# Sparse experts with the tokens as stationary operand, fp32 turns of the inner rows, and early filling of empty places

### What does this kernel compute?

```python
def _L0_ffn_ref(x, sw1, sw2, sw3, ew1, ew2, ew3, wr):
    E, K = (8, 2)
    H = DIM * 4 // 3                      # 341
    shared = silu(x @ sw1.T) * (x @ sw3.T) @ sw2.T
    probs = softmax(x @ wr.T, axis=-1)
    top_p, top_i = top_k(probs, K)
    top_p = top_p / sum(top_p, axis=-1, keepdims=True)
    gates = sum(one_hot(top_i, E) * top_p[..., None], axis=-2)
    u = einsum('bsd,ehd->bseh', x, ew1)
    v = einsum('bsd,ehd->bseh', x, ew3)
    eo = einsum('bseh,edh->bsed', silu(u) * v, ew2)
    return shared + einsum('bsed,bse->bsd', eo, gates)
```

### What does the change do?

Seven things are changed in one step. (1) The tokens become the stationary operand and the weights move: 12 matmuls of 341 columns where there were 36 of 128, and no padding of the inner width from 341 to 384 in them. (2) The inner values then have the tokens on the partitions; three fp32 transposes on TensorE (`flip`) turn them into `ht`, from which the high and low part are taken. The products run two blocks ahead instead of one. (3) The weights are packed and loaded in three pieces for each expert (682, 682 and 768 columns). (4) The empty rows are written by nine plain DMAs over all regions, issued by ScalarE at the start of attention 0; the nine indirect issues are gone. (5) The second scatter starts in two halves, each behind its half of the first, and GpSimd writes the second choice's fields. (6) The split of weights is shared out anew over GpSimd's and VectorE's lists, and the routing's steps come earlier. (7) The eight loads of results go to eight places at once, in place of two buffers.

```diff
+PIECES = ((0, 2 * HID0), (2 * HID0, 2 * HID0), (4 * HID0, HT * D))
+FILLS = [(r * REGION // P, min((r + 1) * REGION // P, (E0 * REGION + P) // P)) for r in range(E0 + 1)]
...
-    POOL_TILES = (2, 5, 8, 11, 14)
+    POOL_TILES = (2, 3, 4, 6)
...
-        tx = [ph.ps(f"tx{i}", [P, 512]) for i in range(2)]
-        rp = tx[0]
+        ht = ph.ps("ht", [P, 512])
+        rp = ph.ps("tx", [P, 512])
+        tx = rp[:].bitcast(F16)
...
                 for b in range(B):
                     for r in range(2):
-                        if b:
-                            sp.wait_ge(m[f"z_add{r}"], b)
-                        sp.dma_start(zb[:, r], src[:, r, b]).then_inc(m[f"z_in{r}"], 16)
+                        sp.dma_start(chosen(r, b), src[:, r, b]).then_inc(z_in[r][b], 16)
...
-                pool.wait_ge(m["r_zero"], 1)
-                for e in range(E0 + 1):
-                    pool.indirect_dma_start(xs_dram, bass.IndirectOffsetOnAxis(zidx[:, e:e + 1], 0), zsrc[:],
-                                            None).then_inc(m["scatz"], 16)
                 pool.wait_ge(m["r_idx1"], 1)
-                pool.wait_ge(m["r_meta1"], 1)
-                for t in range(TILES):
-                    pool.indirect_dma_start(xs_dram, bass.IndirectOffsetOnAxis(idx[:, 1, t:t + 1], 0), xrow[:, t],
-                                            None).then_inc(m["scat1"], 16)
+                for half in range(2):
+                    some = slice(half * 8, half * 8 + 8)
+                    pool.wait_ge(m[f"scat{half}"], 8 * TILES)
+                    pool.tensor_copy(xrow[:, some, D:D + 1], ztab[:, 1, some].unsqueeze(2)).then_inc(m["r_meta1"], 1)
...
-                    for dst, col in ((up, 0), (vp, KC * P)):
-                        for h in range(HT):
-                            for kc in range(KC):
-                                last = three(dst[i % 2][:, h * P:(h + 1) * P], lambda p: wcol(p, h, col + kc * P, P),
-                                             lambda p: xt[:, p, kc, e * P:(e + 1) * P] if kind == "s" else
-                                             xb[:, e % 3, p * KC + kc],
-                                             h == 0 and kc == 0, h == HT - 1 and kc == KC - 1)
+                    for dst, col in ((up, 0), (vp, HID0)):
+                        for kc in range(KC):
+                            for n, (p, q) in enumerate(((0, 0), (1, 0), (0, 1))):
+                                last = pe.matmul(dst[i % 2][:, 0:HID0],
+                                                 xt[:, p, kc, e * P:(e + 1) * P] if kind == "s" else
+                                                 xb[:, e % 3, p * KC + kc],
+                                                 wcol(q, kc * 2 * HID0 + col, HID0), start=kc == 0 and n == 0,
+                                                 stop=kc == KC - 1 and n == 2, skip_group_check=True)
                     last.then_inc(m["uv_full"], 1)
 
+                def flip(i):
+                    pe.wait_ge(m["h_ready"], i + 1)
+                    if i:
+                        pe.wait_ge(m["hl_r"], i)
+                    for h in range(HT):
+                        last = pe.transpose(ht[:, h * P:(h + 1) * P], hv[:, i % 2, h * P:(h + 1) * P], ident32[:])
+                    last.then_inc(m["t_full"], 1)
...
+                    if 0 <= i + 2 < NB:
+                        if i + 2 == FIRST:
+                            pe.wait_ge(m["r_blocks"], 1)
+                        held[i + 2] = weights(i + 2)
+                        products(i + 2, held[i + 2])
                     if 0 <= i + 1 < NB:
...
+                        flip(i + 1)
                     if 0 <= i:
                         down(i, held.pop(i))
...
-RANK_AT = 2
-META_AT = 8
-LO_EACH = (1, 1, 1, 1, 1, 2, 3, 4, 2, 2, 1, 1)
+RANK_AT = 1
+LO_EACH = (0, 0, 0, 0, 1, 3, 3, 3, 3, 3, 3, 2)
...
+                to, blank, filled = fill
                 act.wait_ge(m["w0_lo"], 3)
                 act.wait_ge(m["wo_lo"], 4)
+                for a, e in FILLS:
+                    act.dma_start(to[a * P:e * P, :].rearrange("(n p) w -> n p w", p=P),
+                                  blank.unsqueeze(0).to_broadcast([e - a, P, ROW])).then_inc(filled, 16)
                 act.wait_ge(m["init"], N_INIT)
```

More of the change, by code:

```diff
@@ L658, with moe_phase @@
 FIRST = 12
-def moe_phase(nc, name, w_dram, xt, xrow, y, ident, wr_dram, upper_dram, ztab_dram, tab_dram, xs_dram, z_dram):
-    WC = 2 * KC * P + D
+PIECES = ((0, 2 * HID0), (2 * HID0, 2 * HID0), (4 * HID0, HT * D))
+FAR = 1 << 20
+FILLS = [(r * REGION // P, min((r + 1) * REGION // P, (E0 * REGION + P) // P)) for r in range(E0 + 1)]
+def moe_phase(nc, name, w_dram, xt, xrow, y, ident, wr_dram, upper_dram, ztab_dram, tab_dram, xs_dram, z_dram, eye_dram,
+              blank_in):
+    WC = HT * D
+    WT = sum(n for _, n in PIECES)
     NW, NX = 6, 8
@@ L671, in moe_phase @@
     NB = len(BLOCKS)
-    FAR = 1 << 20
     with ExitStack() as ctx:
@@ L676, in moe_phase @@
         wsc = ph.sb("wsc", [P, 1])
-        w = ph.sb("w", [P, E0 + 1, 2, HT, WC], F16)
-        sil = ph.sb("sil", [P, 2, HT * P])
+        w = ph.sb("w", [P, E0 + 1, 2, WT], F16)
+        sil = ph.sb("sil", [P, 2, HID0])
         hv = ph.sb("hv", [P, 2, HT * P])
@@ L684, in moe_phase @@
         yb = ph.sb("yb", [P, 3, D])
-        zb = ph.sb("zb", [P, 2, TPB, D])
+        ident32 = ph.sb("ident32", [P, P])
         wr32 = ph.sb("wr32", [P, KC, E0])
@@ L704, in moe_phase @@
         idx = ph.sb("idx", [P, 2, TILES], U32)
-        cnt = ph.sb("cnt", [P, E0 + 1])
-        zidx = ph.sb("zidx", [P, E0 + 1], U32)
-        zf = ph.sb("zf", [P, E0 + 1])
+        gates = ph.sb("gates", [P, 2, TILES])
+        cnt = ph.sb("cnt", [P, E0])
         more = ph.sb("more", [P, E0, TILES])
@@ L720, in moe_phase, with chosen @@
         yp = [ph.ps(f"yp{i}", [P, 512]) for i in range(2)]
-        tx = [ph.ps(f"tx{i}", [P, 512]) for i in range(2)]
-        rp = tx[0]
+        ht = ph.ps("ht", [P, 512])
+        rp = ph.ps("tx", [P, 512])
+        tx = rp[:].bitcast(F16)
         m = {n: ph.sem(n) for n in (
-            "const_in w_hi w_lov w_lop w_sc c_set wr_hi wr_lo r_logits r_sub r_exp r_own r_hot r_rank r_idx0 r_idx1 r_zero"
-            " r_blocks r_meta1 scat0 scat1 scatz uv_full sil_r h_ready hh_r hl_r y_full y_out tx_full xb_r z_add0"
-            " z_add1 z_in0 z_in1").split()}
+            "const_in w_hi w_lov w_lop w_sc c_set wr_hi wr_lo r_logits r_sub r_exp r_own r_hot r_rank r_idx0 r_idx1"
+            " r_blocks r_meta1 scat0 scat1 scat2 scat3 uv_full sil_r t_full h_ready hh_r hl_r y_full y_out tx_full xb_r z_add0"
+            " z_add1").split()}
         w_in = [ph.sem(f"w_in{i}") for i in range(NW)]
         x_in = [ph.sem(f"x_in{i}") for i in range(NX)]
+        z_in = [[ph.sem(f"z_in{r}_{b}") for b in range(B)] for r in range(2)]
         z_done = [ph.sem(f"z_done{i}") for i in range(3)]
-        eid, ebase, thr, jrow, jstart, zbase, tri = (slice(a, b) for a, b in TAB)
+        eid, ebase, thr, jrow, jstart, tri = (slice(a, b) for a, b in TAB)
         def lo_count(q):
             return sum(1 for i in range(q + 1) if i not in POOL_TILES)
+        def chosen(r, b):
+            if r:
+                return wst[:].rearrange("p q c -> p (q c)")[:, b * TPB * D:(b + 1) * TPB * D].rearrange(
+                    "p (t d) -> p t d", d=D)
+            return xrow[:, b * TPB:(b + 1) * TPB, 0:D].bitcast(F32)
         def lo_tiles(count):
@@ L745, in _ @@
                 sp.dma_start(ztab[:].rearrange("p r t -> p (r t)"), ztab_dram).then_inc(m["const_in"], 16)
+                sp.dma_start(ident32[:], eye_dram).then_inc(m["const_in"], 16)
                 sp.dma_start(upper[:], upper_dram).then_inc(m["const_in"], 16)
@@ L754, in _ @@
                     e = EXPERT[q // HT]
-                    sp.dma_start(wst[:, q % NW], w_dram[e * HT + q % HT]).then_inc(w_in[q % NW], 16)
+                    at0, n = PIECES[q % HT]
+                    sp.dma_start(wst[:, q % NW, 0:n], w_dram[e, :, at0:at0 + n]).then_inc(w_in[q % NW], 16)
                 sp.wait_ge(m["r_blocks"], 1)
-                sp.wait_ge(m["scat0"], 16 * TILES)
-                sp.wait_ge(m["scatz"], 16 * (E0 + 1))
-                sp.wait_ge(m["scat1"], 16 * TILES)
+                for i in range(4):
+                    sp.wait_ge(m[f"scat{i}"], 8 * TILES)
                 for e in range(EB):
@@ L778, in _ @@
                 pool.memset(wsc[:], WSCALE).then_inc(m["c_set"], 1)
-                pool.memset(zsrc[:], 0).then_inc(m["c_set"], 1)
+                pool.memset(hv[:], 0.0).then_inc(m["c_set"], 1)
                 pool.memset(ones[:], 1.0).then_inc(m["c_set"], 1)
                 pool.wait_ge(m["c_set"], 3)
-                pool.memset(zsrc[:, D:D + 1], FAR).then_inc(m["c_set"], 1)
                 for n, q in enumerate(POOL_TILES):
                     pool.wait_ge(m["w_hi"], q + 1)
-                    pool.tensor_tensor(wst[:, q % NW], wst[:, q % NW], bcast(wsc[:], P, WC),
```

(153 more changed lines are left out.)

18 lines of the change are left out of this document (4 added, 14 removed).

### What did one profiled run look like?

The page is one execution under the profiler, slowest core; times in us unless marked ns, Lnnn a source line. Parts: engine busy times, 40 slices in busy tenths (PEclk is TensorE's granted clock), DMA queues, the critical chain, the costliest instruction groups (busy, mean ns, idle before and its releaser), DMA issues. The chain is left out here.

```text
span 1785.2 us, 38568 instructions
## 1 busy us (share of the span) xinstructions
PE 1303.1 (73%) x14556; PEld 953.3 (53%) x14556; DVE 965.2 (54%) x2426; ACT 822.5 (46%) x1631; POOL 639.0 (36%) x554
## 2 busy tenths in 40 slices
PE   1599999999999999998226269999116666642993
PEld 1367667776677776676215257777113444431551
DVE  4466565656566655555366322222456777774336
ACT  5665555656555555554154212223154555535331
POOL 1353444444444423333134711111323444443501
PEclk9899999999999999999658679999555666655997
DMA  2200000000000000000313511110310000000101
GB/s 88 71 10 14 13 10 9 14 14 13 13 13 10 9 5 4 4 2 5 100 43 110 193 58 54 50 53 25 94 53 1 0 0 0 0 0 21 36 0 47
DMA packets 38049, 56.23 MB, mean 31 GB/s; under 512 B 7533, under 2 KB 30447, under 8 KB 37520
## 3 DMA queue, kind: packets, MB, share of 16 engines
q1 hardware_dynamic: 34064, 44.54, 8.2%
q0 software_dynamic: 3840, 9.66, 1.5%
HBM read 40.33 MB, written 14.76 MB: 31 GB/s over the span
## 5 line engine op out<-in xcount | busy, mean ns | idle before, releaser
L1330 PE MATMUL a_pj<-xt,a_w 128*128 128x512 f16 x768 | 190.6, 386 | 23.4 <-DMA a_beta<-betas 12.9
L1594 ACT ACTIVATE a_ms<-a_mem 128x516 f32<-128x516 f32 x112 | 67.4, 601 | 271.8 <-PE a_mem L1482 271.8
L1330 PEld LDWEIGHTS a_pj<-xt,a_w 128*128 128x128 f16 x768 | 65.8, 99 | 106.0 <-issue 27.6
L1709 DVE RECIPROCAL a_rdk<-a_numk 128x2 f32<-128x2 f32 x112 | 19.0, 170 | 190.7 <-PE a_numk L1467 190.1
L1300 POOL TENSOR_TENSOR a_sm<-a_sm,a_red 128x512 f32<-128x512 f32 x32 | 33.4, 1042 | 207.8 <-DVE a_red L1664 207.8
L973 DVE TENSOR_TENSOR f_hv<-f_vp,f_sil 128x384 f32<-128x384 f32 x55 | 30.6, 557 | 137.2 <-ACT f_sil L914 137.2
L1645 DVE SCALAR_TENSOR_TENSOR a_sg<-a_x,a_ee 128x512 f32<-128x512 f32 x128 | 100.1, 782 | 7.6 <-ACT a_ee L1560 7.2
L914 ACT ACTIVATE f_sil<-f_up 128x384 f32<-128x384 f32 x55 | 26.8, 488 | 161.6 <-PE f_vp L822 161.6
L808 POOL DMA_INDIRECT y_by_choice<-f_yb,f_xg x39 | 38.4, 984 | 175.2 <-ACT f_yb L931 175.2
L1295 POOL TENSOR_TENSOR a_vs<-a_v,a_vs 128x512 f16<-128x512 f32 x64 | 73.6, 1160 | 74.6 <-ACT a_v L1566 74.4
L2006 POOL TENSOR_TENSOR a_sds<-a_sd,a_sds 128x512 f16<-128x512 f32 x51 | 66.1, 1325 | 89.5 <-ACT a_sds L1978 89.5
(11 more groups left out here) (270 smaller groups left out, 3616.1 us busy)
## 6 DMA issues: line engine op xcount, KB each, us to landing
f_wst<-w_ffn SPq DMA_DIRECT2D x33, 384.0 KB, 4.7
f_xg<-x_by_expert SPq DMA_DIRECT2D x39, 130.0 KB, 2.1
a_wst<-w_attn SPq DMA_DIRECT2D x24, 192.0 KB, 2.4
f_zb<-y_by_choice SPq DMA_DIRECT2D x8, 512.0 KB, 4.3
x_first<-x_turned SPq DMA_DIRECT2D x4, 512.0 KB, 5.7
a_at<-wo_attn SPq DMA_DIRECT2D x1, 2048.0 KB, 12.3
y_attn<-a_yst SPq DMA_DIRECT2D x128, 16.0 KB, 1.5
y<-y_attn SPq DMA_DIRECT2D x4, 512.0 KB, 6.8
```

Of the source, the lines that this page charges most:

```text
L1330: last = pe.matmul(out, wa(i), xa(j), start=start and n == 0, stop=stop and n == 2, skip_group_check=True)
L1594: act.activation(ms[:, :, :, 0:DH + 1], mem[:, :, :, 0:DH + 1], ACT.Copy).then_inc(m["ms_r"], 1)
```

### How long did it take before?

| what | value |
|---|---|
| median of 3 runs | 1786.81 us (1786.52 to 1789.93) |
| profiled execution | 1787.03 us, span 1785.2 us |
| TensorE / VectorE / ScalarE / GpSimd busy | 73% / 54% / 46% / 36% |
| hardware DMA queue | 34064 packets, 44.54 MB, 8.2% of 16 engines' span |
| expert phase | from about 928 us to 1276 us of the span |
| longest wait of TensorE in it | 37.6 us, ended by the DMA f_xg<-x_by_expert |

### What happened to the run time?

New time over old: 1.2435, so slower.

The changed kernel takes 2221.62 us (median; 2219.54 to 2224.84) against 1786.66 us before; the ratio is 1.2435, 95% interval 1.2409 to 1.2461.

| stretch of the profiled span, us | before | after | difference |
|---|---|---|---|
| start to the start of the expert phase | 928.5 | 1461.2 | +532.7 |
| there to the first turn of scattered rows on TensorE | 110.3 | 90.8 | -19.5 |
| there to the issue of the last scatter of results | 207.8 | 142.1 | -65.7 |
| there to the end of GpSimd's last addition | 29.0 | 18.2 | -10.8 |
| there to the end | 509.6 | 506.8 | -2.8 |

A forecast was written before the change was run, and what follows sets the result against it. TensorE was taken as the limit in the expert stage. Gains of 42 (blocks), 25 (wait before experts) and 8 (tail) made 75 us, less some 3 us for issuing fills: 1715 us, range 1692 to 1744 us.

The forecast's parts named there:

- less some 3 us for issuing the fills on ScalarE: Fills of empty places: issuing them on ScalarE was to take some 3 us off the summed gain of 75 us.
- The way to the other side: Fills at half of 0.3 MB per us hold ScalarE before attention: 120 us lost, about 1832 us; slower had chance 0.04.
- The gain of an expert block: Sparse-expert stage: each of 39 blocks falls from 4.9 to about 3.9 us, about 42 us in all.
- follow each other without a gap: Expert stage: the 39 blocks run gapless on TensorE, 200 matmuls in 20 us, 49 or 4.9 us a block.
- a product with 341 columns: Expert block: scaled from 512-column products at 245 ns, each costs 163 ns; 12 make 2.0 us, replacing 3.4 us.
- the three fp32 turns: Expert block: turning the inner values adds 3 x 168 ns = 0.5 us.
- The gap in front of the experts: TensorE's 37.6 us wait for scattered rows: 12.7 us of empty writes go, scatter starts 10 to 15 us sooner; about 25 us.
- the tail: End of the expert phase, sums coming pair by pair: loses about 8 us when all eight loads are issued at once.
- The early filling: Before the experts: nine issues writing empty places between the scatters go, saving 12.7 us of the 25 us.

### Why was the prediction wrong?

The main cause: nine plain DMAs that fill the empty places were issued in a row by ScalarE in front of its first work of the attention. Eight of them had an outer count of 17 blocks and so ran on one of the 16 DMA engines at 27 GB/s, and ScalarE was held 517 us until they had drained far enough. With the same bytes cut into fills of 16 blocks, and nothing else changed, the DMA engines moved 320 GB/s and the kernel took 1700.05 us instead of 2221.62 us.

- **The step that failed: "less some 3 us for issuing the fills on ScalarE".** The nine issues were to cost some 3 us, and the fills were to drain beside the attention. It cost 532.7 us up to the start of the expert phase: 517 us of hold (ScalarE's first activation of the attention came at 578.55 us, before at 61.66), and 16 us that remain, put down to weight loads that were late while the fills went on until about 737 us (61.8 + 18.24 MB at 27 GB/s): GpSimd waited 92.6 us for them, before 48.7 us. The hold stands in front of everything, since TensorE's products wait for ScalarE to empty their banks (TensorE waited 525.5 us for it at one place). Fills of 17 blocks issued one at a time, some 100 us apart, showed the second cost by itself: no hold (1.302 us at most for an issue), but 1776.71 us, 80 us over the kernel without fills, with loads that landed in 14.8 us instead of 2.4 us. Even the issuing alone, with the fills spread over the engines, took 7.15 us and not 3.
- **The way to the other side was the right one, and its size was wrong.** It named ScalarE held by its queue, and priced it from the mean rate of another queue, 0.3 MB per us, halved: 120 us; a slower kernel had a chance of 4%. The rate was 0.027 MB per us. The 0.3 MB per us are what 16 engines move together, as they were worked out from a share of 16 engines' time, and the fills had one of them. That the fills go from DRAM to DRAM was not the reason: cut into 16 blocks, they do too. The hold also ended before the fills were through (578 against about 737 us), when about two of them were left. The step needed a look at how the new transfer is cut, not a rate of transfers cut otherwise. The Trainium skill's page "DMA: Bandwidth & Descriptors", section "Why a DMA increments its semaphore by 16 and not by 1", says that a DMA uses the largest number of engines up to 16 that divides the slowest dimension (leaving out those of size 1) of both its sides; for 17 that is one, for 16 all. The trace agrees: DMA share 0.06 and 27 GB/s with 17, 0.98 and 320 GB/s with 16.
- **The gain of an expert block was underestimated.** A block was expected to fall from 4.9 to about 3.9 us, or 42 us in all. It takes 3.28 us: 39 blocks x 1.6 us = 63 us, and the whole stretch is 65.7 us shorter. Two readings of the kernel before were at fault. Blocks were taken to follow each other without a gap, but TensorE was busy 18.80 of 20 us there: between the turn of rows and the first product lay 0.64 us, 0.25 us of it idle, and now 0.22 us, with TensorE busy 20.00 of 20 us. These 0.42 us for a block were in no term; what closed the gap was not tested by itself. And busy time by count was taken for what one matmul adds. It says too much where groups take turns, because the end of a group runs under the start of the next: six products are shown as 1.03 us long, and the next six start 0.88 us behind them. So a product with 341 columns was put at 163 ns (from a stage whose granted clock was 0.99, so the clock is not the reason), and by the starts it takes 145 ns (by busy time and count it is 173 ns); the three fp32 turns were put at 0.5 us and take 0.33 us (by busy time and count 0.5 us again).
- **The gap in front of the experts and the tail were about right in direction and size.** The wait in front of the first expert block was to shrink by about 25 us and shrank by 19.5 (scatter 9.8 us sooner, no empty rows on GpSimd). The tail, from the last scatter of results to the last addition, was to lose 8 us and lost 10.8.
- **The early filling earns nothing even when it is spread.** With fills of 16 blocks the expert phase starts 14.6 us late (943.1 against 928.5 us). Of these, 7.4 us are ScalarE's first activation behind the ten issues (68.52 us, without fills 61.13); the rest is put down to the DMA engines, busy for 56 us at the start of the attention, as GpSimd waited 61.8 us for loads of weights, without fills 47.5 us. It then gains 11.4 us in front of the experts (87.0 against 98.4 us). The kernel took 1700.05 us with spread fills and 1697.08 us without any, and the intervals of their ratios to the kernel before, 0.9493 to 0.9535 and 0.9486 to 0.9525, overlap. Both times are in the range that was forecast for the change, but by terms that offset each other: the blocks gained 21 us more than reckoned, and the early filling gained nothing.

### What carries over to other kernels?

Price a new DMA by its own shape: see how its outer count divides over the DMA engines, and take a rate only from a transfer cut the same way. An engine that computes should not issue a row of long transfers ahead of its own work where they share one DMA engine: here its program stood 517 us behind them, and 7.15 us where they were spread. A low DMA share is no proof of free DMA: 0.06 was one engine busy all the time, and with the fills issued apart, at a share of 0.08, loads of weights landed in 14.8 us instead of 2.4 us. And take the cost of one matmul from the starts of a run of them, not from a group's busy time by count: 145 ns against 173 ns here.

### What did the hardware show unexpectedly?

An issue on ScalarE took 0.6 to 1.3 us when no fill or one was unfinished ahead of it, or when the transfers ahead were spread over the engines (ten issued in 7.15 us, with about 50 us of transfer still ahead). It took 84.47 us when two fills of 2.26 MB were unfinished on a single DMA engine. What exactly is full then (descriptors or bytes on that engine) was not tried.

A load of 192 KB landed in 14.8 us in the median, instead of 2.4 us, while one DMA engine carried the fills one after another.
